# Router logits taken from the rows ahead of the second LayerNorm, in the last stage of a graph-attention and mixture-of-experts kernel

### Which function is being tuned?

```python
x = x + _attention(_layernorm(x, ln1_g, ln1_b), Wqkv, Wproj)   # ends with out @ Wproj
x = x + _moe(_layernorm(x, ln2_g, ln2_b), Wrouter, W1, W2)

def _layernorm(x, g, b):
    m = jnp.mean(x, axis=-1, keepdims=True)
    v = jnp.var(x, axis=-1, keepdims=True)
    return (x - m) * jax.lax.rsqrt(v + LN_EPS) * g + b

def _moe(x, Wrouter, W1, W2):                                  # Wrouter is 768 x 8
    logits = xf @ Wrouter
    topk_w, topk_idx = jax.lax.top_k(logits, K)                # K = 2
    topk_w = jax.nn.softmax(topk_w, axis=-1)
    ...                                                        # 8 experts, each weighted by topk_w
```

### What was edited?

The router's weights are multiplied by the norm's scale once, and the sums of scaled weights and of shift times weights over the 768 rows are formed once, by six float32 matmuls with a matrix of ones (`constants`), behind the first product. The logits are formed from transposes of the un-normed rows and mended with mean and inverse deviation in `top`. Transposes and router products move: turn(t-1) runs between the halves of product(t), route(t-1) behind product(t); for the last tile, route(8) and the first three transposes of tile 9 run inside the last product's second half. The norm itself is still applied for the gathered rows; that of the last tile now stands behind the gates on DVE.

```diff
+    lncol = put("lncol", [128, 2, KD], f32, at=put.end)
+    wrgb = put("wrgb", [128, KD, 2 * NE], f32, at=put.end)
+    ones128 = put("ones128", [128, P], f32, at=put.end)
+    rconst = put("rconst", [P, 2 * NE], f32, at=put.end)
...
                 for h in range(2):
                     for k in range(KD):
+                        if t == T - 1 and h == 1 and k == KD - 2:
+                            route(T - 2)
+                            turn(T - 1, range(KD // 2))
                         last = three(pe, bank(4 + 2 * u + h, P, HALF), oxhi[:, u, k * P:(k + 1) * P],
                                      oxlo[:, u, k * P:(k + 1) * P], wphi[:, k, h * HALF:(h + 1) * HALF],
                                      wplo[:, k, h * HALF:(h + 1) * HALF], k == 0, k == KD - 1)
                     if t == T - 1 and h == 0:
                         last.then_inc(sem("o_half"), 1)
+                    if h == 0 and t >= 1:
+                        turn(t - 1)
                 last.then_inc(sem("o_y"), 1)
 
-            def turn(t):
-                if t == T - 1:
-                    pe.wait_ge(sem("n2_row"), T)
+            def turn(t, ks=range(KD)):
+
+                if t < T - 1:
+                    pe.wait_ge(sem("o_read"), t + 1)
+                elif 0 in ks:
+                    pe.wait_ge(sem("o_half"), 2)
                 else:
-                    pe.wait_ge(sem("n2_row"), t + 1)
+                    pe.wait_ge(sem("o_read"), T)
                 if t >= 1:
                     pe.wait_ge(sem("rows_lo"), t)
+                for k in ks:
+                    at = k // 3 * BANK + k % 3 * P
+                    last = pe.transpose(ps[:, at:at + P], accr[:, t % 2, k * 128:(k + 1) * 128], ident[0:P, 0:P])
+                last.then_inc(sem("rows_raw" if KD - 1 in ks else "tile_raw"), 1)
+
+            def constants():
+
+                pe.wait_ge(sem("router"), 2)
                 for k in range(KD):
-                    if t == T - 1 and k == KD // 2:
-                        last.then_inc(sem("tile_raw"), 1)
-                        pe.wait_ge(sem("n2_row"), T + 1)
-                    at = k // 3 * BANK + k % 3 * P
-                    last = pe.transpose(ps[:, at:at + P], xnr[:, t % 2, k * 128:(k + 1) * 128], ident[0:P, 0:P])
-                last.then_inc(sem("rows_raw"), 1)
+                    last = pe.matmul(bank(3, P, 2 * NE), ones128[:, :], wrgb[:, k, :], start=k == 0, stop=k == KD - 1)
+                last.then_inc(sem("router"), 1)
 
             def route(t):
                 if t == 0:
                     pe.wait_ge(sem("route_dve"), WR_SPLIT)
+                if t == 1:
+                    pe.wait_ge(sem("router"), 4)
                 if t >= 2:
                     pe.wait_ge(sem("logit_read"), t - 1)
                 if t == T - 1:
@@ -1486,21 +1506,19 @@
                 for k in range(KD):
                     if t == T - 1 and k == KD // 2:
                         pe.wait_ge(sem("rows_lo"), t + 1)
-                    pe.matmul(bank(2 + t % 2, P, 2 * NE), ythi[:, k, :], wrhl[:, k, :], start=k == 0, stop=False)
-                    last = pe.matmul(bank(2 + t % 2, P, NE), ytlo[:, k, :], wrhl[:, k, 0:NE], start=False, stop=k == KD - 1)
+                    hi, lo = (ylhi[:, k, :], yllo[:, k, :]) if t == T - 1 and k < KD // 2 else (ythi[:, k, :], ytlo[:, k, :])
+                    pe.matmul(bank(2 + t % 2, P, 2 * NE), hi, wrhl[:, k, :], start=k == 0, stop=False)
+                    last = pe.matmul(bank(2 + t % 2, P, NE), lo, wrhl[:, k, 0:NE], start=False, stop=k == KD - 1)
                 last.then_inc(sem("logit_raw"), 1)
 
             for t in range(T):
                 product(t)
-                if t >= 2:
-                    route(t - 2)
-                if t >= 1:
-                    turn(t - 1)
-            pe.wait_ge(sem("o_read"), T - 1)
-            keep_busy(pe, 4, 6)
-            route(T - 2)
-            turn(T - 1)
-            keep_busy(pe, 4, 4)
+                if t == 0:
+                    constants()
+                if 1 <= t < T - 1:
+                    route(t - 1)
+            keep_busy(pe, 4, 2)
+            turn(T - 1, range(KD // 2, KD))
             route(T - 1)
 
...
+            for i, v in enumerate((ln2g, ln2b)):
+                sp.dma_start(lncol[:, i, :], v.rearrange("(k r) -> r k", r=128), allow_slow_non_contiguous=True)\
+                    .then_inc(sem("wr_in"), 16)
...
-                sp.wait_ge(sem("n2_row"), t + 1 if t < T - 1 else T + 1)
+                sp.wait_ge(sem("n2_row"), t + 1)
...
+            pool.memset(ones128[:, :], 1.0).then_inc(sem("router"), 1)
...
+            def first_hi():
+                act.wait_ge(sem("tile_raw"), 3 * T + 3)
+                act.activation(ylhi[:, :, :], bank(0, 128, 3 * P).rearrange("p (k c) -> p k c", k=3), ACT.Copy)\
+                    .then_inc(sem("tile_hi"), 1)
+
             def last_hi():
                 act.wait_ge(sem("logit_raw"), T - 1)
-                act.wait_ge(sem("tile_raw"), 3 * T + 3)
-                act.activation(ythi[:, 0:3, :], bank(0, 128, 3 * P).rearrange("p (k c) -> p k c", k=3), ACT.Copy)\
-                    .then_inc(sem("tile_hi"), 1)
                 act.wait_ge(sem("rows_raw"), T)
                 act.activation(ythi[:, 3:KD, :], bank(1, 128, 3 * P).rearrange("p (k c) -> p k c", k=3), ACT.Copy)\
                     .then_inc(sem("rows_hi"), 1)
...
-            act.wait_ge(sem("wr_in"), 16)
-            act.activation(wrhl[:, :, 0:NE], wrst[:, :, :], ACT.Copy).then_inc(sem("route_act"), 1)
+            act.wait_ge(sem("router"), 2)
+            act.activation(wrhl[:, :, 0:NE], wrgb[:, :, 0:NE], ACT.Copy).then_inc(sem("route_act"), 1)
             for t in range(T):
                 if t >= 1:
                     y_hi(t - 1)
+                if t == T - 1:
+                    first_hi()
+                    last_hi()
                 root(t)
                 if t + 2 < T:
                     o_hi(act, t + 2)
-            last_hi()
...
+                    dve.wait_ge(sem("rows_raw"), t - 1)
                 order.did(dve.tensor_tensor(halves(row), two(4 + 2 * u, P, HALF), halves(xain(t)[:, :]), ALU.add))
                 order.wait()
                 dve.sem_inc(sem("o_read"), 1)
                 row = accr[:, u, :]
                 dve.wait_ge(sem(f"xar_in{u}"), 32 * (t // 2 + 1))
                 dve.wait_ge(sem(f"sum_out{u}"), 16 * (t // 2))
+                dve.wait_ge(sem("rows_raw"), t - 1)
                 for h, name, n in ((0, "o_half", 1), (1, "o_y", T)):
                     part = slice(h * HALF, (h + 1) * HALF)
                     dve.wait_ge(sem(name), n)
                     order.did(dve.tensor_tensor(row[:, part], bank(4 + 2 * u + h, P, HALF), xain(t)[:, part], ALU.add))
                     order.wait()
+                    dve.sem_inc(sem("o_read" if h else "o_half"), 1)
                     order.did(dve.bn_stats(bn[:, u, 6 * h:6 * h + 6], row[:, part]))
-                dve.sem_inc(sem("o_read"), 1)
+                    if h == 0:
+                        y_lo(t - 1)
+                        top(t - 1)
+                        first_lo()
                 order.wait()
                 alone(dve)
                 order.did(dve.bn_aggr(stat[:, u, 0:2], bn[:, u, :]))
                                   ythi[:, :, :].rearrange("p (a k) c -> p a (k c)", a=2).bitcast(f32), ALU.subtract)\
                     .then_inc(sem("rows_lo"), 1)
 
+            def first_lo():
+                dve.wait_ge(sem("tile_hi"), 3 * T + 1)
+                dve.tensor_tensor(yllo[:, :, :], bank(0, 128, 3 * P).rearrange("p (k c) -> p k c", k=3),
+                                  ylhi[:, :, :].bitcast(f32), ALU.subtract).then_inc(sem("tile_lo"), 1)
+
             def last_lo():
-                dve.wait_ge(sem("tile_hi"), 3 * T + 1)
-                dve.tensor_tensor(ytlo[:, 0:3, :], bank(0, 128, 3 * P).rearrange("p (k c) -> p k c", k=3),
-                                  ythi[:, 0:3, :].bitcast(f32), ALU.subtract).then_inc(sem("tile_lo"), 1)
                 dve.wait_ge(sem("rows_hi"), T)
                 dve.tensor_tensor(ytlo[:, 3:KD, :], bank(1, 128, 3 * P).rearrange("p (k c) -> p k c", k=3),
                                   ythi[:, 3:KD, :].bitcast(f32), ALU.subtract).then_inc(sem("rows_lo"), 1)
 
             def top(t):
+                u = t % 2
                 dve.wait_ge(sem("logit_raw"), t + 1)
-                order.did(dve.tensor_copy(half[:, t % 2, :], bank(2 + t % 2, P, 2 * NE)[:, NE:2 * NE]))
+                order.did(dve.scalar_tensor_tensor(half[:, u, :], rconst[:, 0:NE], stat[:, u, 0:1], bank(2 + u, P, 2 * NE)[:, NE:2 * NE],
+                                                   ALU.mult, ALU.subtract))
                 order.wait()
-                order.did(dve.tensor_tensor(logit[:, t, :], bank(2 + t % 2, P, NE), half[:, t % 2, :], ALU.add))
+                order.did(dve.tensor_tensor(logit[:, t, :], bank(2 + u, P, NE), half[:, u, :], ALU.subtract))
```

(48 more changed lines are left out.)

### What did one profiled run look like?

The page is one execution under the profiler, slowest core; times in us unless marked ns, Lnnn a source line. Parts: engine busy times, 40 slices in busy tenths (PEclk is TensorE's granted clock), DMA queues, the critical chain, the costliest instruction groups (busy, mean ns, idle before and its releaser), DMA issues.

```text
span 1438.4 us, 25380 instructions
## 1 busy us (share of the span) xinstructions
PE 1370.7 (95%) x8947; PEld 1312.5 (91%) x8947; DVE 1137.9 (79%) x1553; ACT 909.3 (63%) x1607; POOL 436.9 (30%) x339
## 2 busy tenths in 40 slices
PE   4998999999999999999999999999998999899997
PEld 3897889899999999899999999999988997799996
DVE  6999999657997625868968688688787888788885
ACT  7887776333674323758478477584888211799995
POOL 1000000000000101536356265363586301454463
PEclk9999999999999999999999999999999999999999
DMA  7001001321445500000000000000001596457651
GB/s 216 11 16 47 23 23 33 99 90 47 152 139 177 167 0 23 1 1 23 2 1 22 0 22 0 0 22 0 22 23 56 152 304 153 140 148 187 152 104 19
DMA packets 50762, 101.29 MB, mean 70 GB/s; under 512 B 8180, under 2 KB 25554, under 8 KB 50670
## 3 DMA queue, kind: packets, MB, share of 16 engines
q1 hardware_dynamic: 42409, 76.05, 17.2%
q0 software_dynamic: 7488, 22.26, 7.7%
q10 hardware_dynamic: 773, 1.79, 0.4%
HBM read 69.23 MB, written 33.71 MB: 72 GB/s over the span
## 4 chain that ended last, share of the span: by engine, by line
PE 69%; DVE 6%; issue 3%; ACT 2%; POOL 1%; DMA 0%; ACTq 0%; POOLq 0%; DVEq 0%
PE ps L460 14%; PE ps L461 14%; PE ps L462 14%; PE ps L1046 5%; PE ps L1095 4%; PE ps L1097 4%; PE ps L1096 4%; PE ps L1072 4%; PE ps L1074 3%; DVE mcol L1327 1%; DVE prlo L1290 1%; PE ps L1528 1%; POOL prlo L1290 1%; PE ps L816 1%; ACT prob L1223 1%
## 5 line engine op out<-in xcount | busy, mean ns | idle before, releaser
L1290 POOL TENSOR_TENSOR prlo<-prob,prhi 125x500 fp32r<-125x500 f32 x180 | 257.8, 1440 | 254.9 <-ACT prob L1223 254.4
L1327 DVE TENSOR_REDUCE mcol<-ps 125x1 f32<-125x1250 f32 x120 | 174.8, 1457 | 66.2 <-PE ps L1046 64.8
L1221 ACT ACTIVATE prhi<-ps 125x500 fp32r<-125x500 f32 x300 | 176.8, 589 | 71.7 <-PE ps L1074 64.7
L1095 PE MATMUL ps<-prhi,vhi 125*128 125x250 f32 x600 | 172.1, 287 | 11.4 <-POOL prlo L1290 6.3
L1223 ACT ACTIVATE prob<-ps 125x500 f32<-125x500 f32 x300 | 176.5, 588 | 1.5 <-DVE prlo L1290 1.5
L1097 PE MATMUL ps<-prlo,vhi 125*128 125x250 f32 x600 | 168.5, 281 | 0.0
L1096 PE MATMUL ps<-prhi,vlo 125*64 125x250 f32 x600 | 167.6, 279 | 0.0
L1072 PE MATMUL ps<-qst,kst 128*125 128x250 f32 x600 | 155.5, 283 | 1.3 <-issue 1.3
L1074 PE MATMUL ps<-q,k 128*125 128x250 f32 x600 | 153.6, 280 | 0.0
L460 PE MATMUL ps<-hhi,pthl 125*125 125x384 f32 x400 | 153.5, 384 | 0.0
L1290 DVE TENSOR_TENSOR prlo<-prob,prhi 125x500 fp32r<-125x500 f32 x120 | 106.0, 883 | 48.3 <-ACT prob L1223 46.9
(11 more groups left out here) (368 smaller groups left out, 3852.7 us busy)
## 6 DMA issues: line engine op xcount, KB each, us to landing
w1all<-in_L_ffn_W_dram SPq DMA_DIRECT2D x8, 1152.0 KB, 12.8
w2st<-in_L_ffn_W_dram SPq DMA_DIRECT2D x8, 1152.0 KB, 7.0
wqst<-in_L_ffn_Wqkv_dram SPq DMA_DIRECT2D x12, 384.0 KB, 4.1
out_dram<-accr POOLq DMA_DIRECT2D x10, 375.0 KB, 8.2
hid_d<-tin SPq DMA_DIRECT2D x10, 336.0 KB
hin<-hid_d SPq DMA_DIRECT2D x10, 336.0 KB
xres<-in_x_dram SPq DMA_DIRECT2D x10, 336.0 KB
out_dram<-xres SPq DMA_DIRECT2D x10, 336.0 KB
```

The lines of the kernel that those rows point to most:

```text
L1095: pe.matmul(ps[:, b:b + GQ], vhi[e][:, kt, :], hi, start=kt == 0, stop=False)
L1221: act.activation(prhi[:, n % RING, :], bank(3 + n % 3, P, 2 * GQ), ACT.Exp, scale=float(HD) ** -0.5)
L1290: eng.tensor_tensor(prlo[:, n % RING, :], prob[:, n % 3, :], prhi[:, n % RING, :].bitcast(f32), ALU.subtract)\
L1327: dve.tensor_reduce(mcol[:, e, t:t + 1], ps[0:P, 0:N], AX.X, ALU.max, negate=True).then_inc(sem("max"), 1)
```

### How fast was the old version?

| what | value |
|---|---|
| time, median of 3 runs | 1440.41 us (1436.21 to 1443.60) |
| time of the profiled execution | 1440.18 us |
| its span in the profile | 1438.4 us |
| PE, DVE, ACT, POOL busy | 95%, 79%, 63%, 30% of the span |
| projection stage, first to last product | 1124.0 to 1201.7 us in the span |
| one tile in the middle of it (product 6.2, 12 router matmuls 1.3, 6 transposes 0.72) | 8.23 us |
| DVE idle in such a tile, ahead of the residual | 0.8 us |
| expert stage: first gather begins / PE's first product | 1221.9 / 1230.7 us |

### What did the forecast say?

TensorE was taken to bound the projection stage, busy for all of 40 us. Costs and gain summed as 2.5 - 1.9 + 2.1 + 0.5 = 3.2 us, taken as 2.5 for less load traffic: 1442.9 us, range 1437.5 to 1447.5.

### Did it help?

Change in run time: +0.55%.

| | before | changed |
|---|---|---|
| median of 8 runs each | 1440.50 us (1436.21 to 1443.65) | 1448.78 us (1445.93 to 1456.64) |
| ratio to the kernel before | 1 | 1.0055, 95% interval 1.0041 to 1.0070 |
| time of the profiled execution / its span | 1440.18 / 1438.4 us | 1449.52 / 1447.7 us |
| PE, DVE, ACT, POOL busy | 1370.7, 1137.9, 909.3, 436.9 us | 1376.6, 1140.7, 909.6, 431.5 us |

What follows compares the result with a forecast made beforehand.

Steps and rivals of the forecast that it cites:

- Constants: Start of the projection stage: TensorE waits about 1.1 us for the scaled weights and works about 1.4, costing 2.5 us.
- Last product and tail: End of projection: last product ends 3.7 us later, but about 3.4 us instead of 9.2 follow; gain 1.9 us.
- Norm behind the gates: Last tile's norm, two VectorE passes of 1.02 us, comes between the gates and the count; cost 2.1 us.
- Stores and first gather: Stores of last rows and gates start some 9 us later; the first gather, waiting for both, may start 0.5 us late.
- less contention: At the first gather: it meets less of the expert weights' later loads, so 2.5 us is taken instead of 3.2.
- The other side: Late stores and loads queue up, first gather lands 5 us later, second expert's weights delay products: 1449 us; slower by over 0.5%: 0.08.

### Why was the prediction wrong?

The prediction said about the same time, 1442.9 us with a range of 1437.5 to 1447.5; the kernel takes 1448.8 us, 0.55% above before (0.41 to 0.70%).

The main cause is the wait of the first gather for the gates' store, which now lands behind a large load. The last tile's norm was moved behind the gates, so its rows are stored 12.7 us later. SyncE's program has the 1152 KB of the eighth expert's weights behind the rows' store, and they are issued 0.8 us behind it before and after. The 39 KB of gates, which the gather needs, come when the rows' store has landed and the gates are ready, now 2.1 us behind that load instead of 5.8. They land after 7.4 us, and the gather starts 3.7 us later than its list of rows would allow (4.8 us from list to gather instead of 1.1). With only that load issued ahead of the rows' store, the kernel took 1441.4 us, a ratio of 1.0013 to the kernel before (1.0000 to 1.0026) instead of 1.0055 (1.0041 to 1.0070). In its profile 4.6 us are traced to the move (3.3 us at the gather, 1.3 us in the clock behind it); another 2.2 us lie ahead of the moved load and come from two falls of the clock that its profile doesn't have. The Trainium skill, "DMA: Bandwidth & Descriptors", section "Queues, rings and completion order", says that transfers issued by one engine share its rings and that their descriptors are consumed in ring order; the trace agrees, with 7.4 us for the gates behind the load and at most some 4.3 us with the load long done.

- **Constants.** The prediction counted 1.1 us of pause and 1.4 us of work for TensorE. The pause is 1.13 us in the trace but was worth 1.45 us when the constants were put behind the second product, where they take 1.23 us. Together that is 2.7 us instead of 2.5, about right.
- **Last product and tail.** It said that the last product ends 3.7 us later for the router products and transposes moved ahead of it, and that 1.9 us are gained by the last choice. Together with the constants that is a choice 0.6 us later. It was 1.6 us later in profiles without a fall of the clock and 4.1 us later in the changed kernel's own. The 0.9 us of pause inside the last product were missed: VectorE is still at tile 8's norm when the last product's first half is done, and then adds and takes statistics before it forms the low part of tile 8's transposes, which TensorE needs for the router product. The prediction had read the slack of a middle tile, not this order. With that low part formed ahead of the addition the wait was gone, but the kernel took 1448.4 us, as half clock came at other places.
- **Norm behind the gates.** 2.1 us were forecast, and from gates to count (of each expert's rows) it takes 2.14 us instead of 0.16, so 2.0 more. Right. With the norm put back ahead of the last choice the count came 0.9 us earlier, the gates were stored in time, and the kernel took 1442.2 us.
- **Stores and first gather.** This is the step that failed: "it may start a further 0.5 us late", and then 0.7 us taken off for less contention. The wait was 3.7 us beyond the list. The prediction saw that two stores stand in a row, but left out that the eighth expert's load is held up with the rows' store and now comes just ahead of the gates. The gather itself did get faster, 4.06 instead of 5.95 us, so this credit of 1.9 us was even undersized.
- **Clock.** The sum had no term for it. TensorE stood still for 2.9 us ahead of the gathered rows and came back at 1.2 GHz: 7.45 us from the first transposes to the first GELU instead of 6.20. With ten more unread matmuls (those that keep the clock up) in that pause it was 6.20 us again, and the kernel took 1444.3 us.
- **The other side.** The prediction named late stores that queue up and land the first gather 5 us later, 1449 us, as the way to a slower kernel, and gave it 8%. The late stores were indeed the largest part, but that the number fits the 1448.8 us is partly luck: the wait for them was 3.7 us, the second expert's weights held up nothing (204.3 us behind the first GELU before and after), and the rest came from the clock, which this way didn't hold.

The sum by the places counted from the first product's start: 1.6 us at the last choice, 0.3 for one more operation in it, 2.0 for the norm, 3.7 for the store, less 1.9 for the faster gather, plus 1.25 for the clock, is 6.95 us of 9.5 in the profile; the other 2.5 us are two falls of the clock ahead of the last choice, at the constants and inside the last product, that other executions with the same instructions there don't show. How often they come, and so how the median's 8.3 us divide, stays open. The Trainium skill, "TensorE: Matmul & The Clock Gate", section "What's actually happening", says that how many matmuls run slow at a kernel's start varies from run to run with the phase at that start. No run here measures a kernel's first matmuls; the falls behind a pause vary in the same way, for of four profiles with the same pause of 1.1 to 1.2 us two show one.

### What carries over to other kernels?

When work is moved behind others, follow what its result triggers on the DMA queue, and list what else the same queue issues in between: a load that nobody needs yet shouldn't be held back until it stands just ahead of a small transfer that a waiting engine needs. Moving one load ahead was worth as much here as taking the norm back (1441.4 and 1442.2 us). When a wait grows, fill it with matmuls that nobody reads up to the landing: here the ones sized for the old wait ended 2.9 us too early, and the clock fell.

A last tile deserves its own timeline: its engines are in another order than in a middle tile, and slack read from the middle doesn't hold there.

With all that repaired at once (norm back, constants behind the second product, load ahead, low part ahead) the kernel took 1437.3 us, a ratio of 0.9986 (0.9972 to 1.0000) to the kernel before: the loss is gone, but a gain from the new order isn't shown.

### What did the runs show of the hardware?

The same short pause of TensorE can be followed by 1.2 GHz or not. Behind the pause of 1.1 to 1.2 us at the constants, two profiles (the changed kernel, and the one with tile 8's low part moved) have a granted clock of 0.57 between 1134 and 1138 us, and two (the load moved, the norm moved) have 1.00. Behind the pause of 0.86 us inside the last product two of five profiles show a fall. Pauses of 2.8 to 4.2 us ahead of the gathered rows were followed by 1.2 GHz in three profiles of three, each with another pause of 2.3 to 3.0 us ahead of the one-hot matmuls of the places; in the kernel before, with 2.6 us there and 1.0 us earlier, and in the run with ten more unread matmuls, with 0.7 us, the first gathered rows met the full clock.

A store of 39 KB in small pieces took 7.4 to 7.5 us behind a load of 1152 KB issued 2.1 us earlier (three profiles), and at most some 4.3 us with that load issued 11 us ahead of it. Loads of 1152 KB of this kind took 8.9 us in the median from issue to landing in the changed kernel, so by estimate this one was done 0.6 us ahead of the gates. The first gather of 128 rows took 5.95 us from issue to landing in the kernel before, where a weight load of 1152 KB was issued about 0.3 us ahead of it, and 4.0 to 4.1 us in five profiles where none was issued that close ahead; that the load is the reason is not tested by a run of its own.
